# A two-sequence transformer layer: where the three ternary feed-forward matrices are summed and rounded, and which copies of the other weights are made when

## What was changed

Only the gate matrix goes through whole ahead of the first tile. The up matrix is read in halves beside the first tile: 16 to sum, 12 again to round (four are still in their buffers), with its stores between; the down matrix's 16 sums follow in the same stream of 44 loads through four buffers. Down's rounding begins with the four halves still held, so it reads 12 again. The stores of q, k and v from the ring and the five early copies of fuse units go; the first tile's turn reads q, k, v and all fuse units from the float32 inputs, and Pool issues all 24 copies, one behind each ring load from `fs` on, in place of two out of three for 13. The diff, cut:

```diff
-    EARLY = (4, 7, 10, 13, 15)
-    casts = ([("f1", u) for u in EARLY] + [("f1", u) for u in range(16) if u not in EARLY]
-             + [("o", u) for u in range(2)])
-    BACK = [(key, u) for key in "kqv" for u in range(2)]
+    units = (5, 6, 0, 4, 1, 2, 3, 7)
+    casts = [("f1", u) for u in range(16)] + [(key, u) for key in "kqvo" for u in range(2)]
 
     def ring_direct(it, key, u):
 
-        return (it, key) in ((-1, "q"), (-1, "k"), (-1, "v"), (0, "o")) or (it == 0 and key == "f1" and u not in EARLY)
+        return it == -1 and key in ("q", "k", "v") or it == 0 and key in ("f1", "q", "k", "v", "o")
 
     def pool_cast(e, w, i):
         key, u = casts[i]
...
-        for g, (wi, key, u) in enumerate(units):
+        load_w(e, WORD[7])
+        for g, u in enumerate(units):
             w.wait_ge(*s["wq_q"].at(g))
-            e.dma_start(slot(s_w[key], u), qo[g % 4][:, :]).then_inc(*s["wq_out"].mark(g, slot=g % 4))
+            e.dma_start(slot(s_w["g"], u), qo[g % 4][:, :]).then_inc(*s["wq_out"].mark(g, slot=g % 4))
+            if u == 0:
+                sp_stream(e, w, 0)
+            if u == 4:
+                sp_stream(e, w, 1)
+                sp_stream(e, w, 2)
...
-        for wi in range(2):
-            for u in WORD[0::2]:
-                w.wait_ge(*s["wq_in"].at(wi, u))
-                e.drain()
-                e.activation(ajunk[:, :], wsl[u][:, :], AF.Abs, bias=0.0, scale=1.0,
-                             accum_out=wqa[:, wi * 8 + u:wi * 8 + u + 1])
-            e.drain().then_inc(*s["wq_absA"].mark(wi))
-            for g in range(8 * wi, 8 * wi + 8):
-                w.wait_ge(*s["wq_mag"].at(g))
-                if g >= 4:
-                    w.wait_ge(*s["wq_out"].at(g - 4))
-                e.activation(qo[g % 4][:, :], wsl[units[g][2]][:, :], AF.Sign, bias=epsb[:, 3:4], scale=1.0,
-                             saturate=False).then_inc(*s["wq_q"].mark(g))
-
-                if wi < 1 and g > 8 * wi:
-                    w.wait_ge(*s["wq_q"].at(g - 1))
-                    load_w(e, wi + 1, units[g - 1][2])
-            if wi < 1:
-                w.wait_ge(*s["wq_q"].at(8 * wi + 7))
-                load_w(e, wi + 1, units[8 * wi + 7][2])
-
+        for u in WORD[0::2]:
+            w.wait_ge(*s["wq_in"].at(u))
+            e.drain()
+            e.activation(ajunk[:, :], wsl[u][:, :], AF.Abs, bias=0.0, scale=1.0, accum_out=wqa[:, u:u + 1])
+        e.drain().then_inc(*s["wq_absA"].mark())
+        for g, u in enumerate(units):
+            w.wait_ge(*s["wq_mag"].at(g))
+            if g >= 4:
+                w.wait_ge(*s["wq_out"].at(g - 4))
+            e.activation(qo[g % 4][:, :], wsl[u][:, :], AF.Sign, bias=epsb[:, 3:4], scale=1.0,
+                         saturate=False).then_inc(*s["wq_q"].mark(g))
 
...
-    DS_ACT = {9: 6, 16: 8, 23: 10, 30: 12, 37: 14}
-    DS_DVE = {12: 7, 19: 9, 26: 11, 33: 13, 39: 15}
-
-    def sp_back(e, w, i):
-        key, u = BACK[i]
-        n = ring_pos[-1, key, u]
-        w.wait_ge(*s["ring"].at(n))
-        e.dma_start(slot(s_w[key], u), ring[n % NR][:, :]).then_inc(*s["back"].mark(key, u, slot=i))
-
-    def sp_d_sums(e, w):
-
-        e.dma_start(onesd[0:1, 0:128], onesf_r[:, :]).then_inc(*s["onesd"].mark(0))
-        e.dma_start(onesd[:, 128:129], onesf_c[:, :]).then_inc(*s["onesd"].mark(1))
-        for i in range(3):
-            sp_back(e, w, i)
-        for h in range(NH):
-            if h in (4, 5, 6):
-                sp_back(e, w, h - 1)
...
+    STREAM = [("u", "sum", h) for h in range(NH)] + [("u", "round", h) for h in range(NH - 4)] + \
+        [("d", "sum", h) for h in range(NH)]
+
+    def u_half(i):
+        return i + 12 if i < 4 else i - 4
+
+    SUM_PROJ = 10
+    SUM_ACT = (10, 11) + tuple(28 + h for h in (0, 2, 3, 5, 6, 8, 9, 11))
+    SUM_AT = {n: SUM_PROJ + n for n in range(6)} | {4 + (k - 12) * 38 // 32: k for k in range(28, 44)}
+    TOTAL_AT = 6
+    ROUND_AT = {8: (0, 1), 9: (2, 3)} | {10 + j * 4 // 3: (4 + j,) for j in range(12)}
+
+    def sp_stream(e, w, k):
+
+        key, kind, h = STREAM[k]
+        if 4 <= k < 16:
+            w.wait_ge(*s["ds_a" if k - 4 in SUM_ACT else "ds_v"].at(k - 4))
+        elif 16 <= k < 32:
+            w.wait_ge(*s["uq_q"].at(k - 16))
+            v = u_half(k - 16)
+            e.dma_start(slot(s_w["u"], v // 2, 2048, v % 2 * 2048), uqo[k % 4][:, :]
+                        ).then_inc(*s["uq_out"].mark(k - 16, slot=k % 4))
+        elif k >= 32:
+            w.wait_ge(*s["ds_a" if k - 4 in SUM_ACT else "ds_v"].at(k - 4))
+        e.dma_start(dsb[k % 4][:, :], slot(w_hbm[key], h // 2, 2048, h % 2 * 2048)
+                    ).then_inc(*s["ds_in"].mark(k, slot=k % 4))
+
+    def dve_sum(e, w, k):
+        key, kind, h = STREAM[k]
+        c = h if key == "u" else 24 + h
+        w.wait_ge(*s["ds_in"].at(k))
+        e.reduce_sum(wqd[:, c:c + 1], dsb[k % 4][:, :], AXX, apply_absolute_value=True)
+        e.drain().then_inc(*s["ds_v"].mark(k))
+
+    def act_sum(e, w, k):
+        key, kind, h = STREAM[k]
+        c = h if key == "u" else 24 + h
+        w.wait_ge(*s["ds_in"].at(k))
+        e.activation(dsb[k % 4][:, :], dsb[k % 4][:, :], AF.Abs, bias=0.0, scale=1.0, accum_out=wqd[:, c:c + 1])
+        e.drain().then_inc(*s["ds_a"].mark(k))
+
+    def dve_u_mag(e, w, i):
+        if i >= 4:
+            w.wait_ge(*s["ds_in"].at(12 + i))
+        e.tensor_scalar(dsb[i % 4][:, :], dsb[i % 4][:, :], ffsc[:, 2:3], MAGIC, ALU.mult, ALU.add
+                        ).then_inc(*s["uq_mag"].mark(i))
+
+    def act_u_sign(e, w, i):
+        w.wait_ge(*s["uq_mag"].at(i))
+        if i >= 4:
+            w.wait_ge(*s["uq_out"].at(i - 4))
+        e.activation(uqo[i % 4][:, :], dsb[i % 4][:, :], AF.Sign, bias=epsb[:, 3:4], scale=1.0,
+                     saturate=False).then_inc(*s["uq_q"].mark(i))
...
+    def dve_spread(e, w, m):
+        w.wait_ge(*s["fullD1"].at("scale", m))
+        e.tensor_copy(ffsc[:, 2 + 2 * m:4 + 2 * m], ps["D1"][:, 0:2]).then_inc(*s["freeD1"].mark())
+        e.drain()
+
+    def d_buf(i):
+        return dsb[i] if i < 4 else dqb[i % 4]
+
+    def sp_d_out(e, w, i):
+        v = u_half(i)
+        w.wait_ge(*s["dq_q"].at(i))
+        e.dma_start(slot(s_w["d"], v // 2, 2048, v % 2 * 2048), dqo[i % 4][:, :]).then_inc(*s["dq_out"].mark(i, slot=i % 4))
+
+    def sp_d_in(e, w, i):
+        v = u_half(i)
+        e.dma_start(dqb[i % 4][:, :], slot(w_hbm["d"], v // 2, 2048, v % 2 * 2048)).then_inc(*s["dq_in"].mark(i, slot=i % 4))
+
+    def sp_d_round(e, w):
 
         w.wait_ge(*s["dv"].at(0, "end"))
         w.wait_ge(*s["da"].at(0, "end"))
         w.wait_ge(*s["fl"].at(0, NC - 1))
-        for h in range(NH + 4):
-            if h == H1_AT:
+        for i in (4, 5, 6):
+            sp_d_in(e, w, i)
+        for i in range(NH):
+            sp_d_out(e, w, i)
+            if i == 2:
+                sp_x(e, w, 1)
+            if i == 3:
+                sp_d_in(e, w, 7)
+            if 4 <= i < NH - 4:
+                sp_d_in(e, w, i + 4)
+            if i == H1_AT:
                 sp_h(e, w, 1)
-            if h >= 4:
-                w.wait_ge(*s["dq_q"].at(h - 4))
-                e.dma_start(slot(s_w["d"], (h - 4) // 2, 2048, h % 2 * 2048), dqo[h % 4][:, :]
-                            ).then_inc(*s["dq_out"].mark(h - 4, slot=h % 4))
-            if h < NH:
-                e.dma_start(dqb[h % 4][:, :], slot(w_hbm["d"], h // 2, 2048, h % 2 * 2048)
-                            ).then_inc(*s["dq_in"].mark(h, slot=h % 4))
-
...
-            if it == 0 and (key, u) in BACK:
-                w.wait_ge(*s["back"].at(key, u))
             if (it, key, u) == (0, "g", 0):
-                for g in (12, 13, 14, 15):
+                for g in (4, 5, 6, 7):
                     w.wait_ge(*s["wq_out"].at(g))
+            if (it, key, u) == (0, "u", 0):
+                for i in range(NH - 4, NH):
+                    w.wait_ge(*s["uq_out"].at(i))
             if (it, key, u) == (0, "d", 0):
                 for h in range(NH - 4, NH):
                     w.wait_ge(*s["dq_out"].at(h))
...
-            if (it, key, u) == (0, "f1", 1):
-                for _ in range(len(EARLY)):
-                    pool_cast(e, w, done)
-                    done += 1
-            if it == 0 and late % 3 and done < len(casts):
+            if it == 0 and late and done < len(casts):
                 pool_cast(e, w, done)
                 done += 1
 
...
                     if n in FIRST_AT:
                         pe_fl(e, w, t, FIRST_AT[n])
                     pe_step(e, w, *steps[2 * n])
                     pe_step(e, w, *steps[2 * n + 1])
-                pe_d_total(e, w)
+                pe_total(e, w, 1)
                 for c in range(NC):
                     pe_do(e, w, t, c)
-                pe_d_spread(e, w)
+                pe_spread(e, w, 1)
...
-                for h in range(3):
-                    dve_d_mag(e, w, h)
+                for i in range(6):
```

(134 more changed lines are left out.)

62 lines of the change are left out of this document (17 added, 45 removed).

## The computation

```python
x = x + attn(layernorm(x))       # x: (16, 2048, 1024), D = 1024, 4 heads of 256
x = x + ffn(layernorm(x))
# attn: q, k, v = silu(causal_conv4(x @ W)); chunkwise delta rule (a recurrence over chunks of 32);
#       a short and a long FIR of v; gate = softmax of gelu([x, fir_s, fir_l, delta] @ W_fuse1 + b) @ W_fuse2;
#       o = rmsnorm(gated sum) @ W_o
def _weight_quant(w):            # for w_gate, w_up (4096 x 1024) and w_down (1024 x 4096)
    scale = 1.0 / jnp.clip(jnp.mean(jnp.abs(w)), 1e-05)     # one mean over the whole matrix
    return jnp.clip(jnp.round(w * scale), -1.0, 1.0) / scale
def _bitlinear(x, w):
    return jnp.einsum('bsi,oi->bso', _act_quant(x), _weight_quant(w))
ffn(x) = _bitlinear(silu(_bitlinear(x, w_gate)) * _bitlinear(x, w_up), w_down)
```

## The kernel as it stood

| | |
|---|---|
| device time, three runs | 3875.3, 3880.95, 3882.26 us; median 3880.95 |
| the profiled execution | 3871.96 us, span 3870.4 us (cores 3852.8 to 3870.4) |
| TensorE matmuls busy | 3403.0 us, 88% |
| VectorE, ScalarE, Pool busy | 1787.1, 1611.0, 369.1 us |
| granted clock, by core | 0.957 to 0.98 |
| DMA | 546.99 MB, mean 141 GB/s |
| q0 (Pool's queue), q1, q10 | 343.25, 182.92, 16.78 MB |

### One profiled run, no edit

One profiled execution on the slowest core, in us unless ns is written; L12 is line 12 of the kernel. 1 busy time (PEld: TensorE's weight loads), 2 busy tenths in 40 slices (PEclk: granted clock), 3 DMA queues, 4 the chain that ended last, 5 costly groups with the idle time before them and its releaser, 6 DMA issues.

```text
span 3870.4 us, 63023 instructions; the slowest of 8 cores (3852.8 to 3870.4 us)
## 1 busy us (share of the span) xinstructions
PE 3403.0 (88%) x20951; PEld 1717.1 (44%) x21175; DVE 1787.1 (46%) x3780; ACT 1611.0 (42%) x2865; POOL 369.1 (10%) x559
## 2 busy tenths in 40 slices
PE   1056788999999999999999999999999999999799
PEld 0024434554445444554445444544445444544344
DVE  5625416662276406661275406661366406651343
ACT  3545436551365316451365316451464317541222
POOL 0100002000010002000110002000110002000100
PEclk9987899999999999999999999999999999999899
DMA  7898695875541474245531565145531565145224
GB/s 232 240 237 163 184 258 143 156 137 185 164 121 50 106 242 129 75 88 184 165 112 53 120 226 140 61 93 181 165 113 50 139 211 143 53 95 189 77 67 108
DMA packets 306016, 546.99 MB, mean 141 GB/s; under 512 B 224489, under 2 KB 224651, under 8 KB 273642
## 3 DMA queue, kind: packets, MB, share of 16 engines
q0 software_dynamic: 62384, 343.25, 31.1%
q1 hardware_dynamic: 242170, 182.92, 18.1%
q10 hardware_dynamic: 1152, 16.78, 1.5%
HBM read 490.26 MB, written 57.93 MB: 142 GB/s over the span
## 4 chain that ended last, share of the span: by engine, by line
PE 64%; DVE 11%; DMA 7%; DVEq 6%; issue 5%; ACT 4%; ACTq 2%; POOL 0%; SPq 0%; POOLq 0%
PE psD L1379 21%; PE psD L1620 13%; PE psD L1808 6%; PE psD L850 5%; PE psX L1824 3%; PE psY L1824 3%; DVE z L1693 2%; PE psD L879 2%; DMA dqb<-w_d 2%; DMA wsl<-w_g 1%; DMA wsl<-w_u 1%; PE psD L1525 1%; PE psD L1034 1%; DVEq L1282 1%; PE psX L246 1%
## 5 line engine op out<-in xcount | busy, mean ns | idle before, releaser
L1620 PE MATMUL psD<-ringq,yqf 128*128 128x512 fp8e4 x3984 | 969.1, 379 | 33.7 <-ACT tslc L1671 20.8
L1620 PEld LDWEIGHTS psD<-ringq,yqf 128*128 128x128 bf16 x3984 | 371.0, 98 | 378.8 <-issue 63.4
L1379 PE MATMUL psD<-ff,ring 128*128 128x512 bf16 x2008 | 461.1, 379 | 2.1
L850 PE MATMUL psD<-h,ring 128*128 128x512 bf16 x1472 | 357.0, 388 | 28.6 <-DMA ring<-w_v 19.1
L1391 ACT ACTIVATE hid<-psD,b1b 128x512 bf16<-128x512 f32 x128 | 87.8, 686 | 663.2 <-PE psD L1379 663.1
L1379 PEld LDWEIGHTS psD<-ff,ring 128*128 128x128 bf16 x2048 | 200.6, 98 | 242.1 <-issue 0.8
L1693 DVE SCALAR_TENSOR_TENSOR z<-psD,ystat,tslc 128x512 bf16<-128x512 f32 x256 | 191.8, 749 | 158.7 <-PE psD L1620 91.7
L1671 ACT ACTIVATE tslc<-psD,ystat 128x512 bf16<-128x512 f32 x256 | 175.6, 686 | 188.6 <-PE psD L1620 155.9
L1379 PE MATMUL psD<-h,ring 128*128 128x512 bf16 x976 | 242.0, 384 | 3.5 <-DVE do_feat L264 1.0
L1379 PE MATMUL psD<-do_feat,ring 128*128 128x512 bf16 x1024 | 241.9, 379 | 0.0
L850 PEld LDWEIGHTS psD<-h,ring 128*128 128x128 bf16 x1536 | 143.3, 99 | 215.7 <-issue 70.3
(11 more groups left out here) (324 smaller groups left out, 5202.5 us busy)
## 6 DMA issues: line engine op xcount, KB each, us to landing
ring<-s_wf POOLq DMA_DIRECT2D x117, 1024.0 KB, 7.0
x<-x SPq DMA_DIRECT2D x16, 2048.0 KB, 12.7
ringq<-s_wg POOLq DMA_DIRECT2D x64, 512.0 KB, 4.0
ringq<-s_wu POOLq DMA_DIRECT2D x64, 512.0 KB, 4.0
ringq<-s_wd POOLq DMA_DIRECT2D x64, 512.0 KB, 4.0
wsl<-w_g SPq DMA_DIRECT2D x8, 2048.0 KB, 32.7
wsl<-w_u ACTq DMA_DIRECT2D x8, 2048.0 KB, 31.9
dsb<-w_d SPq DMA_DIRECT2D x16, 1024.0 KB, 22.8
```

The lines of the kernel that those rows point to most:

```text
L850: i = e.matmul(ps[b][:, :], sl[:, k * 512 + (m % 4) * 128:k * 512 + (m % 4) * 128 + 128], h[:, k * 512:(k + 1) * 512], start=(k == 0), sto ...
L1379: i = e.matmul(ps[b][:, :], chunk(sl, k), part(k), start=(k == 0), stop=(k == 31))
L1620: i = e.matmul(ps[b][:, :], yqf[it % 2][:, k * 512 + t2 * 128:k * 512 + t2 * 128 + 128], sl[:, k * 512:(k + 1) * 512], start=(k == 0), sto ...
```

## Forecast, written ahead of the run

The prediction took TensorE to bound most of the span, but not the first 600 us, where a chain through feed-forward loads and the first tile did; -92 - 20 + 45 + 25 = -42 us gave 3839 us, range 3775 to 3895.

## Timing with the edit

The edit cost 2.3% of the run time.

The changed kernel took 4014.02 us in the median of its runs (3954.59 to 4286.62) against 3880.43; the ratio is 1.0228, 95% interval 1.0189 to 1.0266: slower by about 88 us. The median and the longest time contain executions in which one die had a lower clock; the ratio leaves them out. The profiled execution has a span of 3972.7 us on its slowest core, 3923.1 us on its fastest.

A forecast was written before the change was run, and what follows sets the result against it.

The forecast's parts named there:

- The copies in the stage of up and down: Stage of up and down: 24 copies, one behind every ring load, 8.7 us each, delay Pool's ring loads; 25 us lost.
- The 12 reloads and 16 sums at 5.7 us each: Beside the first tile's recurrence: down's loads through four buffers take 160 us against about 105 before; 45 us lost.
- The first matmuls at about 120 us, 92 less: Start of the first tile: with gate alone ahead, its first matmuls come at about 120 us, not 211.6; 92 us gained.
- The write-backs of q, k and v: First tile's projections: dropping these stores removes a 27.8 us one from the chain, partly replaced by a load; 20 us gained.
- The other side: Recurrence held by the 44-half stream, ring starved by copies: 90 and 70 us lost, 3929 us; chance of slower 0.15.

## Afterwards

### Why the prediction was wrong

The forecast was 3839 us, 42 us faster; the kernel is 2.3% slower. Its gains were put at 112 us and came to 88. Its losses were put at 70 us and came to 165. The steps that failed are two: the first tile's fuse layer, which lost 45 us, had no term at all, and 25 us for the copies of weights in gate, up and down stood for two stages that lost 68.

**The main cause.** Pool's float32 transfers came to stand beside the DMA transposes that SyncE issues for the next tile, and the transposes crawled. Before, the four transposes of h took 10 to 14 us and the four of the recurrence's output 10 to 11 us on every core; after, 10 to 89 us (seven of eight cores at 26 or more) and 55 to 90 us. Two stages wait behind them. One is the first tile's fuse layer, 178 us in place of 133: the reloads of the down matrix stand behind the transposes in SyncE's queue, and on core 3 VectorE waited 81.4 us for one of them and TensorE 40.7 us for the GELU behind it. The other is the stretch from up to the second fuse layer, 112.7 us in place of 68.6.

With one wait added, by which Pool's loads are held until the h transposes have landed, and nothing else changed, the fuse layer fell from 178 to 147 us and the kernel from 1.0228 to 1.0112 times the kernel before. That is 31 of the 45 us; of the 14 that stay, core 3 shows 12.4 as TensorE's waits for the loads of fuse units. With the copies of q, k, v and W_o kept out of the down stage as well, the second stretch fell from 112.7 to 67.8 us, all of its loss. That run also freed down's ring loads, for which TensorE had waited 22.5 us on core 3. The trace speaks for the transposes as what ended last: they outlast up by 44 us in the median core, and the second fuse layer starts 64 to 73 us after their end on every core. No run separates the two.

Counted from the DMA packets of core 3, in steps of 5 us (packets of 256 bytes are the transposes'):

```
before, 495-500 us: 513 of 256 B, 80 of Pool's 8 KB
before, 500-505 us: 3583 of 256 B, none of Pool's
after,  497-502 us: 129 of 256 B, 61 of Pool's 8 KB
after,  507-512 us: 216 of 256 B, 60 of Pool's 8 KB
after,  920-925 us: 27 of 256 B, 14 of Pool's 32 KB (4.7 us each), 10 of its 4 KB
with Pool held, 465-470 us: 3154 of 256 B, none of Pool's
```

All 4096 packets pass in 5 to 10 us once Pool's queue runs empty, and few move while it is full. The Trainium skill, "DMA: Bandwidth & Descriptors", section "Queues, rings and completion order", says that each DMA engine takes turns between its queues a whole packet at a time; the counts above agree in direction, with few small packets between large ones.

**Where the gap in Pool's loads went.** This is read from the traces; no run tests it. Before, SyncE issues the h transposes ahead of the store of down's fourth rounded half. On every core Pool's next load into the ring is issued 13.4 us later, and 2299 to 4096 of the 4096 packets have started by then. In the new order they stand behind the store of the eighth half, which waits for a Sign behind a GELU; TensorE runs again by then, and Pool's next load comes 3 to 8 us after them. Seven of the eight cores have 8 packets or fewer started by that time, and the eighth has 1340: it is the one whose transposes took 10 us. With the old copies put back the new order stays, the load comes 5 to 6 us after, and no packet is ahead of it. With only the new copies the order and the 13 us are the old ones, but every fuse unit is now a float32 load: on the six cores where the transposes took 23 to 68 us their first packet starts 13 to 15 us after the issue, on the two where they took 11 and 12 us it starts after 4 to 5 us, as before. So each half of the change closes the gap in its own way.

**The copies in the stage of up and down, counted at 25 us.** The mechanism named, Pool's ring loads queueing behind 24 copies, is right and gave +24 us in gate and up: with the old copies put back alone that stage was at 160.8 us, with the new ones 184.6. Pool issued a copy every 10 to 14 us there and waited for the last but one each time (DMA share 1.00 against 0.75). What was missed is that eight copies reach past up into the down stage, onto the transposes and down's ring loads: +44 us more. The step sized two stages together at 25 us, and they cost 68.

**The fuse layer was not in the sum.** It costs 45 us, and each half of the change brings it about alone: with only the new copies it took 182 us, with only the new reading of up and down 176.5. Before, core 3's DMA engines were at a share of 1.00 in it (503 to 585 us), and SyncE's queue fed ScalarE's work ahead of each GELU; of a stage with no slack and an in-order queue it had to be asked what reaches it. The change also put the next tile's `x` behind stores of rounded halves there, and VectorE waited 32 us for it on core 3, ahead of a wait of 19.5 us of TensorE's; no run tests that alone.

**The 12 reloads and 16 sums at 5.7 us each, counted as 45 us lost in the recurrence.** It lost 52, so the size held, but by luck, since the reason did not. A half of up landed in 12.2 us, not 22.8. With those loads cut to an eighth the recurrence was still at 173.1 us of 179.7; with the operations on VectorE and ScalarE cut instead it was at 151.8, against 127.8 before. The recurrence passes from engine to engine, and 36 us more on VectorE and 38 on ScalarE in the same in-order queues are what it pays for first; the transfers are the second limit. TensorE's granted clock in it fell from 0.77 to 0.64, with TensorE busy for 95 of 179 us instead of 81 of 127. So up to 14 of the 52 us can be slower matmuls; no run separates them.

**The first matmuls at about 120 us, 92 less.** They came at 137.1 us, 73 less. The building of the convolution and FIR matrices, which had stood in the up matrix's sums, now stands in those of gate: VectorE's last sum began at 86.4 us in place of 75.5, and in the chain ahead of it stand two stores of those matrices, 20.2 and 10.4 us long. From there to the first matmul it was 52 us, not the 44 that were carried over from up, with one wait of 23.2 us for a store of rounded gate. The chain of core 0 before held gate's own way already: 55 us from its last sum at 75.5 us to the end of its last rounding, with a longer store in it than the 15.87 us in up's:

```profile
99.42 27.26 DMA s_wg<-qo
126.77 3.72 ACT qo L376
```

**The write-backs of q, k and v, counted at 20 us.** They gave 15 us. With them back in the changed kernel the projections took 107.6 us in place of 94.3.

**The other side.** The strongest way to a slower kernel was put at 3929 us, by a recurrence that loses 90 us and copies that cost 70. It has the sign, but not the way: the recurrence lost 52, gate and up 24, and most of the rest lay behind the transposes.

**Open.** Moving only the transposes back to their old place in SyncE's queue was not tried. In the worst stretch (552 to 557 us, core 3 after) 256-byte packets took 1050 ns each on average although Pool's queue started only 8 packets; at 18 to 30 ns they are fast elsewhere. What they wait for there isn't shown.

### What to carry to other kernels

Before work is moved beside a tile, list what each in-order queue will hold there and who stands behind it: here four transposes held a reload, the reload a Sign, and the Sign the GELU that TensorE waited for, while the result of the transposes was first read 148 us after their issue (469.6 to 617.5 us on core 3). Small-packet transfers such as DMA transposes want a moment in which the casting queue is empty; a wait that makes one was worth 31 us in the fuse layer. And a filler on an engine that a recurrence passes through is not free because the engine is 54 to 62% busy: with 36 and 38 us more on two engines, and the transfers cut small, the recurrence took 45 us more.

### What was not expected of the hardware

- Four DMA transposes with 4096 packets of 256 bytes took 5 to 21 us where Pool's queue held no transfers or soon ran empty, and mostly 45 to 90 us beside its float32-to-bfloat16 transfers, whether these go to the ring (8 KB packets) or from DRAM to DRAM (32 KB packets of 4 to 5 us).
- The DMA engines' busy share says little then: 1.29 at 98 GB/s, against 1.00 at 269 GB/s in the fuse layer before.
- With one copy behind every ring load the DMA engines were at a share of 1.00 with 142 GB/s, where two in three had left a quarter free (0.75 at 144 GB/s).
